# A seven-product feature network: sums finished in two groups, accumulating transfers for three low parts, and the last accumulator block in halves

### What does this kernel compute?

```python
wh = jnp.clip(white_features @ W_ft.T, 0.0, 1.0)   # 512x5120 @ 5120x256
bh = jnp.clip(black_features @ W_ft.T, 0.0, 1.0)   # 512x5120 @ 5120x256
x = jnp.concatenate([wh, bh], axis=1)
x = jax.nn.relu(x @ W1.T + b1)                     # 512 -> 32
x = jax.nn.relu(x @ W2.T + b2)                     # 32 -> 32
evaluation = x @ W3.T + b3                         # 32 -> 1
return evaluation * side_to_move[:, None]
```

### Which lines change?

- Pairs: 8 S instead of 7, 9 C instead of 13, and 3 of a new kind "D". A D pair has the 24 matmuls of a C pair. For its features ScalarE writes minus `high` into `low`, and a transfer that adds (issued by GpSimd, 512 KB a tile, from the input in HBM) makes `raw - high` of it; VectorE makes only the low part of the 2 x 256 weight columns.
- The blocks of the seven-product scheme take other roles, so that the one tile half that is needed alone is smaller by 128 columns (640 instead of 768).
- The sums of an S pair stand in two groups of 1280 columns, each rounded and made low on its own. TensorE takes p5 and p7 after the first group, p6 and the two blocks of `acc` after the second.
- ScalarE splits the D pair behind an S pair before it rounds the sums of that S pair.
- The last block of C is multiplied in two halves of 256 columns into two other banks, with layer 1 of blocks 0 and 1 in between; what `acc[3]` holds is taken into the shared sum earlier.
- Tile 2 also arrives in two transfers.

```diff
-PAIRS = "CCCCSCSCSCCSCSCSCSCC"
+PAIRS = "CCCCSCSCSDSDSDSSCSCC"
...
-SUM_PARTS = (slice(0, 2 * BATCH), slice(2 * BATCH, SUMS))
-PART_MADE = (1, SUM_STEPS)
+SUM_PARTS = (slice(0, SUM_PART), slice(SUM_PART, SUMS))
+PART_MADE = (2, SUM_STEPS)
...
+            for t in range(RING, KT):
+                if transferred(t):
+                    gpsimd.wait_ge(negated, transfers_through(t))
+                    gpsimd.dma_start(low[:, t % RING, BOTH], packed_v[:, t, BOTH],
+                                     accum_op=ALU.add).then_inc(raw_added[t % RING], 16)
...
+                    if transferred(t):
+                        nc.scalar.activation(low[:, s, BOTH], raw[:, s, BOTH], ACT.Copy,
+                                             scale=-1.0).then_inc(negated, 1)
+                    split_high(s, columns(t))
...
+            for p in range(RING // 2, KT // 2):
+                if PAIRS[p] != "D" or PAIRS[p - 1] != "S":
+                    split_pair(p)
+                if PAIRS[p] == "S":
+                    if PAIRS[p + 1] == "D":
+                        split_pair(p + 1)
+                    split_sums(SEVENS.index(p))
...
-                    dve.wait_ge(sums_high_ready, (k + 1) * len(SUM_PARTS))
-                    nc.vector.tensor_tensor(sums_low[:, b, :], sums[:, b, :], sums_high[:, b, :].bitcast(f32),
-                                            ALU.subtract).then_inc(sums_low_ready, 1)
+                    for i, cols in enumerate(SUM_PARTS):
+                        dve.wait_ge(sums_high_ready, k * len(SUM_PARTS) + i + 1)
+                        nc.vector.tensor_tensor(sums_low[:, b, cols], sums[:, b, cols],
+                                                sums_high[:, b, cols].bitcast(f32),
+                                                ALU.subtract).then_inc(sums_low_ready, 1)
+                elif PAIRS[p] == "D":
+                    dve.wait_ge(high_ready, split_through(v))
+                    nc.vector.tensor_tensor(low[:, su:su + 2, W_COLS], raw[:, su:su + 2, W_COLS],
+                                            high[:, su:su + 2, W_COLS].bitcast(f32),
+                                            ALU.subtract).then_inc(low_ready, 2)
...
+                    if transferred(t):
+                        pe.wait_ge(raw_added[t % RING], added_through(t))
...
+                        last = nc.tensor.matmul(to[:, cols], w[:, s, hb * P:(hb + 1) * P], x[:, s, x_cols],
+                                                start=first, stop=(w is low and s == RING - 1))
...
-            for g in range(GROUPS):
-                grouped(g).then_inc(group_done, 1)
-            pe.wait_ge(shared_made, 4)
             for g in range(GROUPS - 1):
-                layer1(g)
+                grouped(g, acc[g]).then_inc(group_done, 1)
+            pe.wait_ge(shared_made, GROUPS + 1)
+            layer1(0)
+            for i, (cols, bank) in enumerate(last_halves):
+                grouped(GROUPS - 1, bank, cols, first=True).then_inc(group_done, 1)
+                layer1(i + 1)
             layer1(GROUPS - 1).then_inc(l1_done, 1)
```

More of the change, by code:

```diff
@@ L49 @@
 WHOLE = slice(0, ROW)
-NO_BLACK = slice(0, H + BATCH)
+UPPER = W1
+LOWER = W0
+SINGLES = slice(P, H + BATCH)
 FINE = 4
@@ L54 @@
     + [[W_COLS, WHITE, BLACK]] * (FINE - 1) + [[WHOLE]] * (RING - FINE)
-ARRIVALS = [PIECES[0], [slice(0, H + BATCH), BLACK]]
-COMES_IN = [[0, 1, 2, 3], [0, 0, 1]]
+ARRIVALS = [PIECES[0]] + [[slice(0, H + BATCH), BLACK]] * 2
+COMES_IN = [[0, 1, 2, 3], [0, 0, 1], [0, 0, 1]]
 PARAMS_AFTER = 2 * RING
 EXTRA = sum(len(p) for p in PIECES) - RING
[L63 to L68, removed]
+T1, T3 = (slice(i * BATCH, (i + 1) * BATCH) for i in range(2))
+S3, S1 = (slice(2 * BATCH + i * P, 2 * BATCH + (i + 1) * P) for i in range(2))
+SUM_PART = 2 * BATCH + 2 * P
+T2, T4 = (slice(SUM_PART + i * BATCH, SUM_PART + (i + 1) * BATCH) for i in range(2))
+S2, S4 = (slice(SUM_PART + 2 * BATCH + i * P, SUM_PART + 2 * BATCH + (i + 1) * P) for i in range(2))
+SUMS = 2 * SUM_PART
+SUM_PARTS = (slice(0, SUM_PART), slice(SUM_PART, SUMS))
 SUM_STEPS = 6
-SUM_PARTS = (slice(0, 2 * BATCH), slice(2 * BATCH, SUMS))
-PART_MADE = (1, SUM_STEPS)
+PART_MADE = (2, SUM_STEPS)
+HALVES = (slice(0, BATCH // 2), slice(BATCH // 2, BATCH))
 def split_through(t):
@@ L82, in columns, with transferred, transfers_through @@
 def columns(t):
-    return NO_BLACK if PAIRS[t // 2] == "S" and t % 2 == 0 else WHOLE
+    return SINGLES if PAIRS[t // 2] == "S" and t % 2 == 0 else WHOLE
+def transferred(t):
+    return PAIRS[t // 2] == "D"
+def transfers_through(t):
+    return sum(transferred(i) for i in range(t + 1))
 def feature_net_kernel(
@@ L103, in feature_net_kernel @@
     ACT = mybir.ActivationFunctionType
-    assert KT % RING == 0 and RING % 2 == 0 and SEVENS[0] >= RING // 2 and SEVENS[-1] < LAST
+    assert KT % RING == 0 and RING % 2 == 0 and SEVENS[0] >= RING // 2 and SEVENS[-1] < LAST - 1
     packed_v = packed.rearrange("(p t) n -> p t n", t=KT)
@@ L118, in sem @@
             return ctx.enter_context(nc.semaphore(name))
-        raw_padded = sb("raw", [P, RING * ROW + H])
-        raw = raw_padded[:, 0:RING * ROW].rearrange("p (s n) -> p s n", s=RING)
+        raw_flat = sb("raw", [P, RING * ROW])
+        raw = raw_flat[:, :].rearrange("p (s n) -> p s n", s=RING)
         high = sb("high", [P, RING, ROW], f32r)
@@ L152, in feature_net_kernel @@
         l1_ps, l2_ps, l3_ps = p1, p5, p6
+        last_halves = ((HALVES[0], p7), (HALVES[1], p6))
         piece_loaded = [[sem(f"piece_loaded{t}_{i}") for i in range(len(a))] for t, a in enumerate(ARRIVALS)]
@@ L158, in feature_net_kernel @@
         tile_used = sem("tile_used")
+        negated = sem("negated")
+        raw_added = [sem(f"raw_added{s}") for s in range(RING)]
         sum_made = sem("sum_made")
@@ L161, in feature_net_kernel @@
         sums_low_ready = sem("sums_low_ready")
-        sums_used = sem("sums_used")
         sevens_done = sem("sevens_done")
@@ L184, in loaded, with added_through @@
             return (turn if s < len(ARRIVALS) else turn + 1) * 16
+        def added_through(t):
+            return 16 * sum(transferred(i) for i in range(t % RING, t + 1, RING))
         def quarter(q):
@@ L201, in _ @@
                 sync.wait_ge(low_ready, split_through(t - RING))
+                if transferred(t - RING):
+                    sync.wait_ge(negated, transfers_through(t - RING))
                 sync.dma_start(raw[:, t % RING, :], packed_v[:, t, :]).then_inc(raw_loaded[t % RING], 16)
@@ L236, in _, with split_pair, split_sums @@
                     split_high(s, cols)
[L237 to L253, removed]
+            def split_pair(p):
+                for t in (2 * p, 2 * p + 1):
+                    s = t % RING
+                    act.wait_ge(raw_loaded[s], loaded(t))
+                    act.wait_ge(tile_used, t - RING + 1)
+                    if transferred(t):
+                        nc.scalar.activation(low[:, s, BOTH], raw[:, s, BOTH], ACT.Copy,
+                                             scale=-1.0).then_inc(negated, 1)
+                    split_high(s, columns(t))
+            def split_sums(k):
+                b = k % SUM_BUFS
+                if k >= SUM_BUFS:
+                    act.wait_ge(tile_used, 2 * SEVENS[k - SUM_BUFS] + 2)
+                for cols, made in zip(SUM_PARTS, PART_MADE):
+                    act.wait_ge(sum_made, k * SUM_STEPS + made)
+                    nc.scalar.activation(sums_high[:, b, cols], sums[:, b, cols],
+                                         ACT.Copy).then_inc(sums_high_ready, 1)
+            for p in range(RING // 2, KT // 2):
[5 more added lines that the diff above has]
+                    split_sums(SEVENS.index(p))
+            act.wait_ge(tile_used, 2 * SEVENS[-1] + 1)
+            nc.scalar.activation(shared[:, 1, :], p1[:, :], ACT.Copy).then_inc(p1_copied, 1)
         @block.vector
@@ L279, in make_sums @@
                 s31 = sums[:, b, S3.start:S1.stop].rearrange("p (i n) -> p i n", i=2)
-                a11_a22 = raw_padded[:, u * ROW:u * ROW + 2 * (ROW + P)].rearrange("p (i n) -> p i n", i=2)[:, :, 0:P]
-                a21 = raw[:, u, W1].rearrange("p (i n) -> p i n", i=1).to_broadcast([P, 2, P])
+                at = u * ROW + UPPER.start
+                a11_a22 = raw_flat[:, at:at + 2 * (ROW - P)].rearrange("p (i n) -> p i n", i=2)[:, :, 0:P]
+                a21 = raw[:, u, LOWER].rearrange("p (i n) -> p i n", i=1).to_broadcast([P, 2, P])
                 nc.vector.tensor_tensor(s31, a11_a22, a21, ALU.add).then_inc(sum_made, 1)
@@ L287, in make_sums @@
                 dve.wait_ge(sum_made, k * SUM_STEPS + 2)
-                step(S2, sums[:, b, S1], raw[:, u, W0], ALU.add)
+                step(S2, sums[:, b, S1], raw[:, u, UPPER], ALU.add)
                 dve.wait_ge(sum_made, k * SUM_STEPS + 3)
@@ L293, in make_sums @@
                 dve.wait_ge(sum_made, k * SUM_STEPS + 4)
-                step(S4, raw[:, v, W0], sums[:, b, S2], ALU.add)
```

(58 more changed lines are left out.)

### What does the profiler show before the change?

How to read it: one execution, slowest core, us unless ns; L and a number is a source line. 1 busy time by engine, 2 the same in 40 slices (tenths; PEclk the granted TensorE clock), 3 DMA queues, 4 the chain that set the end, 5 groups by cost and what they waited for, 6 DMA issues and landing times.

```text
span 118.2 us, 1354 instructions
## 1 busy us (share of the span) xinstructions
PE 112.5 (95%) x512; PEld 89.2 (75%) x512; DVE 102.7 (87%) x107; ACT 65.5 (55%) x65; POOL 8.9 (8%) x23
## 2 busy tenths in 40 slices
PE   5988999999899899989999999999999999999983
PEld 2575888887688688868888888888888888888740
DVE  0481989899999999999999999999999999972861
ACT  4553977779438905995279339906962794200000
POOL 1000000000000000089900000000000000000000
PEclk9999999999999999999999999999999999999998
DMA  3999999999969829984999569829970000000000
GB/s 90 285 344 371 421 424 419 414 411 414 374 170 329 315 102 270 310 285 96 372 307 411 206 172 327 307 92 307 300 265 10 0 0 0 0 0 0 6 0 1
DMA packets 6862, 26.39 MB, mean 223 GB/s; under 512 B 1200, under 2 KB 1592, under 8 KB 6856
## 3 DMA queue, kind: packets, MB, share of 16 engines
q1 hardware_dynamic: 6344, 26.22, 61.7%
q0 software_dynamic: 512, 0.09, 0.4%
HBM read 26.30 MB, written 0.00 MB: 222 GB/s over the span
## 4 chain that ended last, share of the span: by engine, by line
PE 53%; DVE 26%; DMA 14%; issue 2%; SPq 1%; ACT 1%; DVEq 0%
PE acc L366 32%; DMA raw<-packed 14%; DVE low L258 7%; DVE sums_low L316 5%; DVE low L320 5%; DVE sums L269 4%; PE p L409 4%; PE p L407 4%; PE p L408 4%; DVE sums L275 3%; PE acc L407 3%; PE acc L409 3%; PE acc L408 3%; SPq L196 1%; DVE sums L282 1%
## 5 line engine op out<-in xcount | busy, mean ns | idle before, releaser
L231 ACT ACTIVATE high<-raw 128x1280 fp32r<-128x1280 f32 (+3 forms) x49 | 46.4, 1004 | 7.5 <-DMA raw<-packed 6.9
L258 DVE TENSOR_TENSOR low<-raw,high 128x1280 fp32r<-128x1280 f32 (+3 forms) x31 | 29.5, 982 | 7.3 <-ACT high L231 6.7
L366 PE MATMUL acc<-high 128*128 128x512 f32 (+1 forms) x106 | 33.7, 393 | 1.0 <-ACT high L231 1.0
L366 PE MATMUL acc<-high,low 128*128 128x512 f32 (+1 forms) x106 | 33.0, 386 | 0.0
L249 ACT ACTIVATE sums_high<-sums 128x1024 fp32r<-128x1024 f32 (+1 forms) x14 | 17.9, 1277 | 25.6 <-DVE sums L275 19.7
L366 PE MATMUL acc<-low,high 128*128 128x512 f32 (+1 forms) x106 | 32.1, 385 | 0.0
L320 DVE TENSOR_TENSOR low<-raw,high 128x2560 fp32r<-128x2560 f32 x9 | 25.2, 2822 | 0.0
L366 PEld LDWEIGHTS acc<-high 128*128 128x128 f32 x106 | 19.9, 190 | 6.1 <-ACT high L231 2.3
L366 PEld LDWEIGHTS acc<-high,low 128*128 128x128 f32 x106 | 19.9, 190 | 4.0
L366 PEld LDWEIGHTS acc<-low,high 128*128 128x128 f32 x106 | 19.6, 188 | 4.0
L316 DVE TENSOR_TENSOR sums_low<-sums,sums_high 128x2560 fp32r<-128x2560 f32 x7 | 19.8, 2822 | 0.0
(11 more groups left out here) (60 smaller groups left out, 77.3 us busy)
## 6 DMA issues: line engine op xcount, KB each, us to landing
raw<-packed SPq DMA_DIRECT2D x38, 640.0 KB, 5.7
raw<-packed SPq DMA_DIRECT2D x2, 256.0 KB, 3.8
raw<-packed SPq DMA_DIRECT2D x3, 128.0 KB, 2.2
raw<-packed SPq DMA_DIRECT2D x1, 384.0 KB, 3.9
w_sb<-w1t POOLq DMA_DIRECT2D x1, 64.0 KB, 2.9
w_diag<-w2t POOLq DMA_DIRECT2D x4, 4.0 KB, 4.3
w_diag<-w3t POOLq DMA_DIRECT2D x4, 0.1 KB, 4.6
b_col<-b POOLq DMA_DIRECT2D x4, 0.1 KB, 4.9
```

What stands on the lines that cost most here:

```text
L231: nc.scalar.activation(high[:, s, cols], raw[:, s, cols], ACT.Copy).then_inc(high_ready, 1)
L258: nc.vector.tensor_tensor(low[:, s, cols], raw[:, s, cols], high[:, s, cols].bitcast(f32), ALU.subtract).then_inc(low_ready, 1)
L366: return nc.tensor.matmul(acc[side * HB + hb][:, cols], w[:, s, hb * P:(hb + 1) * P], x[:, s, start + cols.start:start + cols.stop], start ...
```

### What were the times without the change?

| what | value |
| --- | --- |
| median of 3 runs | 119.57 us (119.34 to 120.04) |
| the profiled execution: its time / its span | 120.04 us / 118.2 us |
| TensorE matmul busy | 112.5 us (95%), 512 matmuls |
| VectorE busy | 102.7 us (87%) |
| ScalarE busy | 65.5 us (55%) |
| VectorE, S pairs (7): BLACK minus WHITE, 1024 columns | 1223 ns each |
| the other sums of one S pair: 256 columns; twice 512; twice 128 | 421; 689 each; 288 each ns |
| low parts of one tile in an S pair: 768 and 1280 columns | 955 and 1490 ns |
| ScalarE, high part of 1280 columns | 1261 ns |
| ScalarE, sums of 1024 and 1536 columns | 1063 and 1491 ns |
| moved by the DMA queues | 26.39 MB, mean 223 GB/s |
| one tile, 640 KB, from issue to landing | 5.7 us (median) |

### What was expected?

TensorE was taken to set the end, one 512-column matmul every 0.23 us, with VectorE barely ahead. Terms -0.7 - 0.7 - 0.1 + 0.4 = -1.1 us gave 118.4 us, range 117.3 to 119.9.

### What happened to the run time?

Run time went up by 2.3%.

The changed kernel took 122.56 us (median, 122.33 to 122.70) against 119.75 us for the kernel before in the same comparison: ratio 1.0233, 95% interval 1.0202 to 1.0263. It is 2.8 us slower; 118.4 us was forecast.

The account below looks back on a forecast made before the run.

Parts of the forecast that it names:

- three matmuls fewer: At the eighth S pair: it takes three matmuls away from TensorE, -0.7 us.
- waits for the sums' low parts: At p5 of S pairs: two groups let TensorE start 1.4 us sooner, removing most of 1.0 us waiting, -0.7 us.
- tile 2 in two pieces: At the loading of tile 2: two transfers instead of one, -0.1 us.
- the tail: After the last pair: shorter last step -0.8 us, layer 1 moved earlier +0.8, half-width matmuls +0.4; together +0.4 us.
- VectorE's small lead: At the late S pairs: VectorE is barely ahead of TensorE and its lead holds, since its work stays the same.
- the strongest way to slower: In three D stretches: added transfers make low parts or sums 1 us late each; end about 121.5 us, slower chance 0.15.
- VectorE's work: Over all pairs: eighth S pair's cost offset by D pairs giving back about 2.1 us each; same to about 0.2 us.

### Why was the prediction wrong?

**The main cause.** The kernel became slower because of six transfers that add into SBUF (they make the low parts of the D pairs' features in VectorE's stead). They took 16.2 us of the 16 DMA engines' time, most of it in a stretch that had less than 9 us free. Without them the kernel took 117.60 us, with them 122.56. The same bytes as plain copies took 9.5 us of engine time and the kernel 117.99 us: of the 5.0 us, 0.4 come with the bytes and 4.6 with the addition, which makes a packet 1.7 times as dear. With the addition in only three of six transfers (8.7 us of engine time) the kernel took 117.79 us. So it is the amount of this work beside the raw loads that hurts, not one adding transfer as such. Engine time alone doesn't give the size of the loss: see what stays open.

**How it reaches the end.** The page of the kernel before shows DMA slices of 9, but also of 2 to 6, between 45 and 80 us. Over 44 to 80 us the engines are 77% busy, 8.3 us free in 36 (the first line; the second is the changed kernel, where the share is 1.04; in each the last three figures are TensorE's granted clock, the DMA share and GB/s):

```profile
44.00:80.00 36.00, 35.68 (x158) 29.23 (x157) 36.00 (x33) 22.64 (x20) 8.36 (x16) 1.00 0.77 260
44.00:80.00 36.00, 33.79 (x148) 27.25 (x147) 31.18 (x42) 26.39 (x25) 12.54 (x21) 1.00 1.04 314
```

In the changed kernel the share is full from 45 us on, and a raw tile lands in 10.5 us instead of 5.7. ScalarE waits 14.4 us for raw tiles instead of 6.9. VectorE, which waited for nothing there, then stands still for 1.08 us (raw tile) and 3.64 us (sums that ScalarE rounds behind the late D pair). VectorE has no spare time to make that up: it is busy without a gap from 70 us to 106 us, and its 4.7 us come back as TensorE's: 4.75 us lost from pair 12 (at 69 us) on, against the pace of one matmul every 0.2266 us. From 70 us to TensorE's last full pair at 103.6 us the chain that ended last runs over VectorE, but for a piece on ScalarE from 97 to 99.5 us; so it is the late VectorE that sets the end, and not TensorE's own wait of 0.75 us for the landing of an adding transfer. The Trainium skill (DMA: Bandwidth & Descriptors, "Issuing engines are not separate DMA queues") says that transfers issued by different engines run on the same 16 DMA engines; by that rule, the trace agrees: the raw queue moved 2.97 MB from 44 to 62 us beside the adding transfers and 5.37 MB without them. For a sum reduced in the DMA path the Trainium skill (Collectives: The Full Stack, "The bandwidth ceiling: the fold count and why AG ≠ RS ≠ AR") names two source reads as what costs, not the addition; the measured factor here is 1.7 in engine time for an HBM source added into SBUF, and no run here shows what it consists of.

**The step that failed.** The forecast was 118.4 us, from -0.7 us (three matmuls fewer), -0.7 (waits for the sums' low parts), -0.1 (tile 2 in two pieces) and +0.4 (the tail). It costed VectorE's side of the D pairs and concluded that VectorE's small lead holds, because its work stays the same. That conclusion failed: VectorE stood still for 4.7 us with its work unchanged. The sum had no term for the DMA engines' time and put the transfers at nothing; they cost 5.0 us. Late low parts or sums stood only as the strongest way to slower, at 121.5 us and a chance of 0.15. That way is roughly what happened, though not as 1 us in each of the three D stretches: all of it came in the third, as waits of 1.08 and 3.64 us. The rows of the kernel before gave a warning: 72.9 us of engine time for 26.2 MB is 2.8 us a MB, 8.7 us for another 3.1 MB as mere copies, against 8.3 us free over 44 to 80 us. No row gave the price of an adding transfer. The rest of the sum, -1.1 us, was too small: with the transfers left out the kernel took 117.60 us, 1.95 us less than before.

**VectorE's work.** It was said to stay the same to about 0.2 us. It did: 102.4 us busy against 102.7, and a D pair costs it 0.69 us against 2.82. What the three D pairs give back is 6.1 us of the kernel's time: as C pairs, with eight S pairs, the kernel took 123.72 us. Equal work was not equal time, because one engine's work was traded for another resource's.

**The waits for the sums.** Said: -0.7 us for the two groups of sums and -0.1 for tile 2 in two transfers. With the old order of pairs and all the rest of the change the kernel took 119.17 us, only 0.4 us less than before (ratio 0.9940 to 0.9990). In its trace the waits at the sums (1.0 us) are gone, but TensorE now waits 0.22 and 0.26 us for the low parts of the C pairs behind two S pairs. From the first S pair (27 us) to pair 15 it gained 0.52 us on the kernel before. So the term was right in kind and somewhat large. Another 0.93 us was there at the first S pair already. That is no measure of tile 2: in the traces of eight kernels with the same program up to there, TensorE started this pair between 27.23 and 28.25 us, against 28.16 in the kernel before. The changed kernel's lead of 1.8 us at pair 12 is made up in the same way: 0.75 us at the first S pair, 0.46 up to pair 8 and 0.62 at pairs 8 to 11, where the kernel before stops for sums and the changed kernel has a D pair.

**The eighth S pair.** Said: -0.7 us. From 119.17 us (old pairs) to 117.60 (eight S pairs, D pairs with the transfers left out) it is -1.6 us, of which three matmuls are 0.7. Another 0.55 is the stop at 54 us that only the old order has: its wait is 0.26 us, but from pair 8 to pair 11 the kernel took 16.19 us, where 69 matmuls at the pace take 15.64. What is left, 0.3 us, is less than the scatter of the runs with the old order (118.49 to 119.72 us in nine of ten).

**The tail.** Said: +0.4 us. The shorter last step gives 0.8, layer 1 of two blocks before the last matmul takes 0.8 back, and twelve half-width matmuls take 0.4 more than six full ones. Measured: 7.69 us against 7.25, +0.44 us. Six half-width matmuls took 0.91 us from the start of the first to the next step, 0.15 us each as said (0.22 for the first, 0.12 for the others).

**The order on ScalarE.** VectorE's longest wait (3.64 us) is for sums that ScalarE rounds after the D pair, which looks like the fault. With the sums first the kernel took 124.13 us, 1.6 us more: the first adding transfer went out 6.6 us later and TensorE stood still for 4.1 us. In that stop its granted clock fell to half, which cost another 2.4 us over the next 24 matmuls. Without that the two orders would be about even (121.7 us, an estimate, against 122.56), and both stand 4 to 5 us above the kernel without the transfers. So the order mainly chooses which engine stops.

**What stays open.** Six plain copies with six more took 15.2 us of engine time and gave 119.18 us, 3.4 us less than the adding ones at 16.2. In the stretch that matters the raw loads got 3.79 MB there and 2.97 MB with the addition, so the two loads were less alike than their totals; that the whole 3.4 us comes from this is inferred, not shown. In the five kernels the loss goes with the raw bytes that got through from 44 to 62 us: 5.37, 4.73, 4.82, 3.79 and 2.97 MB for 117.60, 117.79, 117.99, 119.18 and 122.56 us (4.73 and 4.82 MB, 117.79 and 117.99 us are within the scatter of each other). Up to 9.5 us of added engine time almost nothing is lost (0.4 us). Above it two kernels with nearly the same engine time lost 1.6 and 5.0 us, so either the loss is very steep there or the addition has a further cost when the engines are full; no run tells the two apart.

### What carries over to other kernels?

When work moves from an engine to a transfer, put the transfer's engine time into the sum as for any engine: the free share of the DMA in the stretch where it runs, against the bytes at the price that the same trace shows, and more for one that adds. A DMA queue's latency is part of a ring's depth: with slots refilled only when the last reader is done, landing times that double eat the lead of the engines behind. The order of work on an engine that feeds both a transfer and another engine is a trade of one wait for the other, and the longest wait in the list needn't be the one to remove.

### What did the runs show of the hardware?

An adding transfer of 4 KB rows from HBM into SBUF took 1.7 times the engine time of the same copy (16.2 against 9.5 us for 3.2 MB), and landed in 9.8 us against 7.3 with six in the kernel. In the stretches 46 to 50, 54 to 58 and 58 to 62 us, at a full share, the DMA moved 283, 298 and 297 GB/s with adding transfers and 417, 401 and 416 with plain ones.

With the sums rounded first, TensorE stood still for 4.1 us, until 57.6 us. Its granted clock fell from 1.00 (2.4 GHz) to 0.50 (1.2 GHz) near the middle of that stop and stayed there until about 62 us, over 4 us into the next matmuls (stretches of 2 us: us, busy times, granted clock, DMA share, GB/s):

```profile
54.00:56.00 2.00, 0.00 (x0) 0.00 (x0) 2.00 (x5) 1.72 (x2) 0.00 (x0) 0.93 1.06 209
56.00:58.00 2.00, 0.40 (x1) 0.43 (x2) 2.00 (x3) 2.00 (x3) 0.02 (x1) 0.50 1.03 278
58.00:60.00 2.00, 2.00 (x6) 1.52 (x6) 2.00 (x2) 2.00 (x3) 0.83 (x1) 0.50 1.04 295
60.00:62.00 2.00, 2.00 (x6) 1.52 (x5) 1.32 (x3) 2.00 (x3) 0.86 (x1) 0.50 1.03 400
62.00:64.00 2.00, 2.00 (x9) 1.64 (x8) 2.00 (x5) 1.42 (x2) 0.00 (x0) 0.86 1.04 287
```

Matmuls of 512 columns then came every 0.43 us instead of 0.23; the 24 behind the stop took 7.86 us instead of 5.44. The waits of the changed kernel (1.46 us at most) left the clock at 1.00, so there the loss is waiting alone.

But no single long stop is needed. With eight S pairs and no D pair TensorE waited 1.30, 0.44 and 0.35 us within 4.1 us, with six matmuls in between, and the clock fell to 0.50 all the same, until about 92 us:

```profile
88.00:90.00 2.00, 1.38 (x4) 0.82 (x5) 2.00 (x3) 2.00 (x3) 0.00 (x0) 0.75 0.96 315
90.00:92.00 2.00, 2.00 (x6) 1.52 (x6) 2.00 (x2) 1.49 (x2) 0.00 (x0) 0.50 0.82 243
92.00:94.00 2.00, 2.00 (x9) 1.63 (x8) 2.00 (x2) 0.00 (x0) 0.00 (x0) 0.90 0.17 72
```
